# An attention and mixture-of-experts layer on one core: another order at the end, in one residual, in the front norms, and in the low parts of the weights

## The chip, the cores and the metric

One Trainium2 chip, one core. The metric is device microseconds of one execution, the median of the runs of a kernel. The engines are named as in the profile: PE (TensorE matmul), PEld (its weight load), DVE (VectorE), ACT (ScalarE), POOL (GpSimd), SP (SyncE, which here only issues DMAs).

## What is computed

x is 1024 tokens of 256 features, float32. Attention has 16 heads of 128 with 4 key and value heads, then a feed-forward layer with 2 shared experts and 32 routed ones of which each token takes 6:

```python
q, k, v = heads(x @ wq.T), heads(x @ wk.T), heads(x @ wv.T)
q, k = rmsnorm(q, q_gamma), rmsnorm(k, k_gamma)
attn = 50 * tanh(q @ k.T * SCALE / 50)
attn = softmax(where(causal, -inf, attn))
x = layernorm(x + (attn @ v) @ wo.T)
shared = mean of 2 experts relu(x @ w1 + b1) @ w2 + b2
gates  = top 6 of softmax(x @ router_w + router_b), normalised
routed = sum over e of gates[:, e] * (relu(x @ rw1[e] + rb1[e]) @ rw2[e] + rb2[e])
x = layernorm(x + ...)      # here of shared + routed, with x added through PSUM
```

## The kernel before

**Three matmuls for one.** Each operand of most products is split into a high part (rounded to the type that PE takes at full rate, `_hi`, a copy) and a low part (`_lo`, a subtraction on DVE), and a product is the three passes hi·hi, lo·hi and hi·lo. So before nearly every group of matmuls something has to be split: a copy on ACT or DVE, then a subtraction on DVE. The five programs are written out by hand, one a time per engine, each in a fixed order; semaphores (`x.wait_ge`, `then_inc`) tie them together. An engine never passes an instruction that waits.

**Attention.** The tokens stand in two halves of 512 (`b` = 0, 1), each with a bank of PSUM. Heads are numbered `h`, in groups of four (`g, hg = divmod(h, 4)`) that share keys. A head has five steps (`i` = 0 to 4, `n = 5h + i`): scores, tanh and exp on ACT, and weighing the values. Beside them DVE adds up the probabilities (`add`), splits them (`prob_lo_part`, for steps 1, 3 and 4), and adds the projected output of the head before to the residual: `residual(h, b, half)` is two operations that read a bank of PSUM (`early_ps` for b = 0, `late_ps` for b = 1) and add to `res`. A half of b is two tiles of 128 tokens. The next use of `early_ps` is the projection of the queries of head h + 2 in PE's `early`, and it waits for `res_added` of `residual(h - 2, 0, 1)`.

**Norms of queries and keys.** The sum of squares of a unit (a query head or a key head) is turned by PE, reduced by DVE (`square_sum`, `variance`), raised to the power -1/2 by POOL (`q_rinv`), written to DRAM by SP and read back as a broadcast to all partitions into `rinv_all` (two DMAs), which DVE's `normalise` multiplies in. Units are numbered t: t = 0 to 5 are those of the front (key heads have j = -4 to -1; t = 3, 4, 5 are j = -3, -2, -1), t = 6 is query head 2, t = 7 query head 3. `rinv_all` is a single tile, so the broadcast of unit t waits until `normalise` of unit t - 1 has read it.

**Feed-forward.** The routed experts are laid side by side in 44 steps of 128 hidden rows over all 1024 tokens, steps 2 to 45. Steps 4 to 43 run in a hardware loop. A step's slot is `s = step % 2`. In a step:
- PE `up(step)`: 12 matmuls; then `down(step - 2)`: 12 matmuls.
- ACT `relu(step)`, then `hi(step - 1)` (copies the gated values).
- DVE `hidden_step`: `split_w2(step)` (w2_hi, w2_lo; waits for `down(step - 2)`), the gate (`gated = hidden * gatesT`), `split_w1(step + 2)` (waits for `up(step)`), and `hidden_lo(step)` (waits for `hi(step)`).
`down(step)` waits for `hidden_lo(step)`, `up(step)` for `split_w1(step)`.

**End.** Step 44 is `hidden_step` without `split_w1`, so its gate stands behind `split_w2(44)`. Step 45 is written in halves. On PE `down_ahead(d, b)` is step 44, `down_last(b)` step 45, `turn_result(b)` the transposes for the last norm. Then DVE takes statistics of four tiles, POOL the power and the shift, ACT normalises tiles 0 to 5 and DVE tiles 6 and 7, and three DMAs store the result: tiles 0 to 3, 6 and 7 (SP), 4 and 5 (ACT).

Of the kernel before, what the change touches and what calls it, by code (L numbers as in the profile page):

```python
# [110 lines left out]
UNITS = FRONT + tuple(range(2, H))  # L111

SPREAD = 2

FRONT_PAIR = (0, 1, 2, 1, 2, 0)
FRONT_BEFORE = (None, None, None, 1, 2, 0)
# [78 lines left out]
def f32(ap):  # L195
    return ap.bitcast(F32)
# [6 lines left out]
def layer(nc, dram):  # L203
    with ExitStack() as ctx:
# [82 lines left out]
        def rinv_of(t, b):  # L287

            if t < SPREAD:
                return late_ps if b else early_ps  # L290
            return rinv_all[:, b * QB:(b + 1) * QB]

        x_in = [signal(f"x_in{b}", unit=16) for b in range(NB)]
        gammas_in, res_in = signal("gammas_in", unit=16), signal("res_in", unit=16)
# [145 lines left out]
        def _(sp):  # L440
# [17 lines left out]

            for t in range(SPREAD, len(UNITS)):
                if UNITS[t] == -KVH + 1:  # L460
                    load_wq(1)
                if UNITS[t] == 2:
                    load_wo(1)
                g, hg = divmod(UNITS[t] - 2, G)
                if g >= 0 and hg == 2 and g + 2 < KVH:
                    load_wq(g + 2)
                elif g >= 1 and hg == 0 and g + 1 < KVH:
                    load_wo(g + 1)
                u = t - SPREAD
                sp.wait_ge(q_rinv_done.sem, q_rinv_done.at(t))  # L470
                if u >= 2:
                    sp.wait_ge(rinv_in.sem, rinv_in.at(u - 2))
                sp.dma_start(dram["rinv"][u % 2].rearrange("b p i -> p b i"),
                             q_rinv[:].rearrange("p (b i) -> p b i", b=NB)).then_inc(rinv_out.sem, 16)
                sp.wait_ge(rinv_out.sem, rinv_out.at(u))
                if u >= 1:
                    sp.wait_ge(q_normed.sem, q_normed.at(NB * (t - 1) + 1))
                sp.dma_start(rinv_all[:], dram["rinv"][u % 2].rearrange("b p i -> (b p i)").partition_broadcast(P)
                             ).then_inc(rinv_in.sem, 16)


# [429 lines left out]
        def _(dve):  # L911
# [101 lines left out]
            def o_lo(p):  # L1013
                h, b = divmod(p, NB)
                cols = slice(b * QB, (b + 1) * QB)
                dve.wait_ge(o_hi_done.sem, o_hi_done.at(p))
                nc.vector.tensor_tensor(oT_lo[:, h % 2, cols], o_ps[b], f32(oT_hi[:, h % 2, cols]),
                                        ALU.subtract).then_inc(o_split.sem, 1)

# [66 lines left out]
            for b in range(NB):  # L1086
                q_lo(1, b)
            front_variance(4)
            if is_parted(0):
                prob_lo_part(0)  # L1090
            front_variance(5)
            for n in range(STEPS - NSTEP):
                h, i = divmod(n, NSTEP)
                g, hg = divmod(h, G)

                if i == 0:
                    if h == 0:
                        norm_both(-3)
                    if h >= 1:
                        add(n - 1, 0)  # L1100
                    if 2 <= h + 1 < H:
                        normalise(h + 1, 0)
                    if h >= 1:
                        add(n - 1, 1)
                    if h == H - 2:
                        o_lo(NB * (h - 1) + 1)
                        prob_lo_part(n + 1)
                    if 2 <= h + 1 < H:
                        normalise(h + 1, 1)
                    if h >= 1:  # L1110
                        add(n - 1, 2)
                    if 1 <= h < H - 2:
                        o_lo(NB * (h - 1) + 1)
                    add(n, 0, 1)
                    if h < H - 2 and is_parted(n + 1):
                        prob_lo_part(n + 1)
                    add(n, 2)
                if i == 1:
                    if 2 <= h + 1 < H:
                        q_lo(h + 1, 0)  # L1120
                    add(n)
                    if is_parted(n + 1):
                        prob_lo_part(n + 1)
                    if n == 1:
                        wo_lo_part(0)
                        norm_both(-2)
                    if g + 1 < KVH and hg == 1:
                        k_lo(g + 1, 1)
                    if h + 2 < H:
                        square_sum(nth(h + 2), 0, early_ps)  # L1130
                    if 2 <= h + 1 < H:
                        q_lo(h + 1, 1)
                if i == 2:
# [30 lines left out]
                if i == 4:  # L1164
                    if h == H - 2:
                        mask(n + 2)
                    sum_keys(h, 0)
                    if h >= 1:
                        residual(h - 1, 1, 1)
                    inverse_sum(h, 0)  # L1170
                    if is_parted(n + 1):
                        prob_lo_part(n + 1)
                    if h >= 1:
                        residual(h - 1, 0, 1)
                    if g + 1 < KVH and hg == 0:
                        k_lo(g + 1, 0)
                    if g + 1 < KVH and hg == 2:
                        v_lo_part(g + 1)
                    if g + 1 < KVH and hg == 3:
                        wo_lo_part(g + 1)  # L1180
# [55 lines left out]

            def gate_hidden(g, step):
                s = step % 2
                split_w2(g, step)
                if step == NWHOLE:  # L1240
                    dve.wait_ge(gates_copied.sem, gates_copied.at(1))
                dve.wait_ge(relu_done.sem, relu_done.value(g, routed_event(step)))
# [5 lines left out]
                nc.vector.tensor_tensor(h_lo[:, s, :], gated[:, s, :], f32(h_hi[:, s, :]), ALU.subtract).then_inc(h_split.sem, 1)  # L1248

            def hidden_step(g, step):  # L1250
                gate_hidden(g, step)
                if step + 2 < NSTEPS:
                    split_w1(g, step + 2)
                hidden_lo(g, step)

            def whole_lo(step, b):
# [87 lines left out]
            with dve.Fori(0, ROUNDS) as g:  # L1344
                hidden_step(g, FIRST)
                hidden_step(g, FIRST + 1)
            for step in range(LAST, NSTEPS - 1):
                hidden_step(0, step)
            step, s = NSTEPS - 1, (NSTEPS - 1) % 2
            dve.wait_ge(relu_done.sem, relu_done.value(0, routed_event(step)))  # L1350
            dve.wait_ge(downed.sem, downed.value(0, routed_event(step - 2)))
            for b in range(NB):
                cols = slice(b * QB, (b + 1) * QB)
                nc.vector.tensor_tensor(gated[:, s, cols], hidden[:, s, cols], gatesT[:, cols],
                                        ALU.mult).then_inc(last_gated.sem, 1)
            split_w2(0, step)
            for b in range(NB):
                cols = slice(b * QB, (b + 1) * QB)
# [1 line left out]
                nc.vector.tensor_tensor(h_lo[:, s, cols], gated[:, s, cols], f32(h_hi[:, s, cols]),  # L1360
                                        ALU.subtract).then_inc(last_split.sem, 1)


            for b in range(NB):
                dve.wait_ge(last_downed.sem, last_downed.value(0, DC * b))
                nc.vector.tensor_scalar(outT[:, 0, b * QB:(b + 1) * QB], yT[0][b], shared_b2_mean[:, 0:1], None,
                                        ALU.add).then_inc(y_by_dve.sem, 1)
                statistics(1, b)
            normalise(1, result)

        @block.tensor
        def _(pe):
# [414 lines left out]
                down(0, step)  # L1787

            pe.wait_ge(h_split.sem, h_split.value(0, routed_event(NSTEPS - 2)))
            for d in range(DC):  # L1790
                down_ahead(d, 0)
            down_last(0)
            for d in range(DC):
                down_ahead(d, 1)
            turn_result(0)
            down_last(1)
            turn_result(1)


def laid_out(inputs):  # L1800
# [51 lines left out]
```

## Time and profile before

| what | value |
|---|---|
| median of 3 runs (lowest, highest) | 659.22 us (658.83, 659.5) |
| profiled execution, its own time | 658.4 us |
| its span, first to last instruction | 656.6 us |
| PE busy | 638.3 us, 97% |
| DVE busy | 498.6 us, 76% |
| ACT busy | 411.6 us, 63% |
| POOL busy | 84.8 us, 13% |
| mean granted PE clock | 0.998 of full speed |

The time of an execution is 1.8 us over its span. PE is busy nearly always, so what a wait is worth is seen only where PE stops. In a timeline a row gives the start, the length, and in brackets the idle time ahead of it and what ended it. The lengths of matmuls overlap: in a row of them the starts tell the pace.

### The profile page before, as it was taken

What the parts mean: (1) busy time and instruction counts of PE and PEld (TensorE: products, weight loads), DVE (VectorE), ACT (ScalarE), POOL (GpSimd) and SP (SyncE); (2) the same over time, 40 slices, a digit from 0 to 9 for tenths busy, and PEclk for the clock granted to TensorE, in tenths of its full rate; (3) what the DMA queues carried; (4) which work ended last, traced back from release to release, by engine and by line L of the source; (5) the groups of instructions that cost most, each with busy time, mean ns of one, the idle gap of its engine ahead of it and who ended that gap; (6) DMA issues with size and microseconds to landing.
All of it is one profiled execution on the core that took longest, in us unless ns stands there. A gap on an engine that the chain in (4) does not pass through costs nothing.

```text
span 656.6 us, 10137 instructions
## 1 busy us (share of the span) xinstructions
PE 638.3 (97%) x3198; PEld 525.1 (80%) x3198; DVE 498.6 (76%) x971; ACT 411.6 (63%) x511; POOL 84.8 (13%) x118
## 2 busy tenths in 40 slices
PE   8999999999999999999999999999999999999984
PEld 6887888888888888888888667888888888888863
DVE  4557889889988899888899986666666666666655
ACT  7599898779887797878867464333333333333333
POOL 1232202221122201222021310000000000000001
PEclk9999999999999999999999999999999999999999
DMA  7123121110211111110120101111111111111101
GB/s 256 10 92 94 33 65 35 33 40 25 66 33 33 33 34 33 32 29 7 33 83 1 33 8 32 49 48 48 48 48 48 48 47 46 44 48 46 46 18 64
DMA packets 25605, 30.72 MB, mean 47 GB/s; under 512 B 7392, under 2 KB 21856, under 8 KB 25568
## 3 DMA queue, kind: packets, MB, share of 16 engines
q1 hardware_dynamic: 25008, 29.86, 15.0%
q8 instruction: 19, 0.31, 0.2%
q10 hardware_dynamic: 560, 0.39, 0.2%
q14 instruction: 18, 0.15, 0.1%
HBM read 29.13 MB, written 1.12 MB: 46 GB/s over the span
## 4 chain that ended last, share of the span: by engine, by line
PE 85%; DVE 7%; issue 3%; ACT 2%; POOL 1%; DMA 1%; DVEq 0%; POOLq 0%; ACTq 0%; SPq 0%
PE psum_attn L1380 62%; PE psum_attn L1651 18%; PE psum_attn L1426 4%; DVE res L1043 1%; DVE prob_sum L999 1%; ACT prob_hi L700 1%; DVE key_sum L1023 1%; DVE stats L1209 1%; DVE prob_lo L913 1%; DMA rinv_all<-rinv 1%; PE psum_attn L1376 0%; POOL rstd L575 0%; ACT k_norm L801 0%; DVE prob L1243 0%; ACT qT_hi L857 0%
## 5 line engine op out<-in xcount | busy, mean ns | idle before, releaser
L848 ACT ACTIVATE capped<-psum_attn,b 128x1024 f32<-128x1024 f32 x44 | 49.1, 1117 | 148.6 <-PE psum_attn L1380 148.6
L1248 DVE TENSOR_TENSOR qT_lo<-prob,qT_hi 128x1024 fp32r<-128x1024 f32 x43 | 52.7, 1225 | 76.5 <-ACT qT_hi L857 76.5
L1380 PE MATMUL psum_attn<-x_hi,wq_hi 128*128 128x512 f32 x244 | 100.3, 411 | 1.6 <-DVE res L1043 0.7
L1380 PE MATMUL psum_attn<-x_lo,wq_hi 128*128 128x512 f32 x244 | 95.5, 391 | 0.0
L1380 PE MATMUL psum_attn<-x_hi,wq_lo 128*128 128x512 f32 x244 | 95.3, 391 | 0.0
L668 ACT ACTIVATE capped<-psum_attn 128x1024 f32<-128x1024 f32 (+1 forms) x80 | 74.7, 933 | 7.2 <-PE psum_attn L1380 7.2
L690 ACT ACTIVATE prob<-capped 128x1024 f32<-128x1024 f32 (+1 forms) x80 | 77.5, 969 | 2.2 <-DVE prob_sum L1008 2.0
L1651 PE MATMUL psum_attn<-qT_hi,wq_hi 128*128 128x512 f32 x184 | 73.2, 398 | 3.0 <-DVE qT_lo L1248 1.6
L1651 PE MATMUL psum_attn<-qT_lo,wq_hi 128*128 128x512 f32 x184 | 72.7, 395 | 0.0
L1651 PE MATMUL psum_attn<-qT_hi,wq_lo 128*128 128x512 f32 x184 | 72.5, 394 | 0.0
L1380 PE MATMUL psum_attn<-qT_hi,kT_hi 128*128 128x512 f32 (+1 forms) x192 | 68.6, 357 | 0.8 <-ACT capped L668 0.8
L700 ACT ACTIVATE prob_hi<-prob 128x1024 fp32r<-128x1024 f32 (+1 forms) x44 | 45.2, 1026 | 37.5 <-PE psum_attn L1380 36.6
L1380 PE MATMUL psum_attn<-qT_hi,kT_lo 128*128 128x512 f32 (+1 forms) x192 | 66.6, 347 | 0.0
L1380 PE MATMUL psum_attn<-qT_lo,kT_hi 128*128 128x512 f32 (+1 forms) x192 | 66.3, 346 | 0.0
L999 DVE TENSOR_TENSOR prob_sum<-prob_sum,prob 128x512 f32<-128x512 f32 (+3 forms) x129 | 65.0, 505 | 0.3
L1043 DVE SCALAR_TENSOR_TENSOR res<-psum_attn,inv_sum,res 128x256 f32<-128x256 f32 x128 | 55.2, 474 | 7.4 <-PE psum_attn L1380 7.0
L1380 PE MATMUL psum_attn<-prob,v_all 128*128 128x512 f32 (+3 forms) x208 | 59.6, 410 | 0.0
L1380 PEld LDWEIGHTS psum_attn<-x_hi,wq_hi 128*128 128x128 f32 x244 | 45.8, 188 | 15.3 <-DVE res L1043 2.0
L913 DVE TENSOR_TENSOR prob_lo<-prob,prob_hi 128x1024 fp32r<-128x1024 f32 (+1 forms) x44 | 51.8, 1178 | 7.2 <-ACT prob_hi L700 7.2
L533 POOL TENSOR_TENSOR q_rinv<-q_var,minus_half 128x8 f32<-128x8 f32 x20 | 46.4, 2319 | 84.0 <-DVE q_var L926 74.7
L1380 PEld LDWEIGHTS psum_attn<-x_hi,wq_lo 128*128 128x128 f32 x244 | 45.9, 188 | 10.9
L1380 PEld LDWEIGHTS psum_attn<-x_lo,wq_hi 128*128 128x128 f32 x244 | 45.8, 188 | 10.0
(169 smaller groups left out, 1322.5 us busy)
## 6 DMA issues: line engine op xcount, KB each, us to landing
wq_raw<-in_w SPq DMA_DIRECT2D x92, 128.0 KB, 2.0
rinv_all<-rinv SPq DMA_DIRECT2D x18, 512.0 KB, 4.0
wq_raw<-in_wq SPq DMA_DIRECT2D x4, 512.0 KB, 4.8
wo_raw<-in_wo SPq DMA_DIRECT2D x4, 512.0 KB, 4.4
prob_sum<-in_xT SPq DMA_DIRECT2D x2, 512.0 KB, 4.5
res<-in_x SPq DMA_DIRECT2D x1, 1024.0 KB, 10.1
capped<-in_wkv SPq DMA_DIRECT2D x1, 512.0 KB, 6.7
out_x<-v_all SPq DMA_DIRECT2D x1, 512.0 KB, 2.9
```

What stands on the lines that cost most here:

```text
L533: nc.gpsimd.tensor_tensor(q_rinv[:], q_var[:], minus_half[:], ALU.pow).then_inc(q_rinv_done.sem, 1)
L668: nc.scalar.activation(capped[:, n % 3, 0:w], score_ps[n % 2][:, 0:w], ACT.Tanh, scale=SCALE / CAP).then_inc(tanh_done.sem, 1)
L690: nc.scalar.activation(prob[:, n % 3, 0:w], capped[:, n % 3, 0:w], ACT.Exp, scale=CAP).then_inc(exp_done.sem, 1)
L700: nc.scalar.activation(prob_hi[:, first:w], prob[:, n % 3, first:w], ACT.Copy).then_inc(prob_hi_done.sem, 1)
L848: nc.scalar.activation(hidden[:, s, :], slot[s], ACT.Relu, bias=bias).then_inc(relu_done.sem, 1)
L913: return nc.vector.tensor_tensor(out, whole, f32(hi), ALU.subtract)
L999: op = nc.vector.tensor_tensor(to, to, one, ALU.add)
L1043: last = nc.vector.scalar_tensor_tensor(out=res[:, i, :], in0=bank[:, k * D:(k + 1) * D], scalar=inv_sum[:, h % 2, i:i + 1], in1=res[:, i, ...
L1248: nc.vector.tensor_tensor(h_lo[:, s, :], gated[:, s, :], f32(h_hi[:, s, :]), ALU.subtract).then_inc(h_split.sem, 1)
L1380: mm = nc.tensor.matmul(out, stationary, moving, start=first and j == 0, stop=final and j == len(passes) - 1, skip_group_check=True)
L1426: mm = nc.tensor.transpose(out[:, i * P:(i + 1) * P], rows[:, i * P:(i + 1) * P], ident[:])
L1651: mm = nc.tensor.matmul(yT[d][b], stationary, moving, start=False, stop=False, skip_group_check=True)
```

## The change

- The reciprocals of units t = 3 and t = 5 go to a second tile (`oT_lo[:, 1, :]`, idle until head 1), so a broadcast waits only for the last reader of its own tile. Two of the front's norms stand later in DVE's order: unit 3 behind the splitting of step 1's probabilities, unit 4 behind the first sum of squares of query head 2. The move of `front_variance(5)` changes nothing, as step 0 isn't split.
- In heads with hg = 1 or 2, `residual(h - 1, 0, 1)` goes ahead of `residual(h - 1, 1, 1)`; the reciprocal of the key sums comes behind both.
- In `hidden_step`, `split_w1(step + 2)` goes ahead of the gate.
- At the end both gates (44 and 45) go ahead of `split_w2(44)`; on PE both banks' `down_ahead`, then both `down_last`, then both `turn_result`; on DVE both bias additions, then both statistics.

```diff
+OTHER_RINV = (3, 5)
...
+        def rinv_tile(t):
+            return f32(oT_lo[:, 1, :]) if t in OTHER_RINV else rinv_all[:]
+
+        def rinv_before(t):
+            if t in OTHER_RINV:
+                return t - 2 if t - 2 in OTHER_RINV else None
+            earlier = [k for k in range(SPREAD, t) if k not in OTHER_RINV]
+            return earlier[-1] if earlier else None
...
                 sp.wait_ge(rinv_out.sem, rinv_out.at(u))
-                if u >= 1:
-                    sp.wait_ge(q_normed.sem, q_normed.at(NB * (t - 1) + 1))
-                sp.dma_start(rinv_all[:], dram["rinv"][u % 2]...
+                if rinv_before(t) is not None:
+                    sp.wait_ge(q_normed.sem, q_normed.at(NB * rinv_before(t) + 1))
+                sp.dma_start(rinv_tile(t), dram["rinv"][u % 2]...
...
                 if i == 0:
-                    if h == 0:
-                        norm_both(-3)
...
                         prob_lo_part(n + 1)
+                    if h == 0:
+                        norm_both(-3)
                     add(n, 2)
...
                         wo_lo_part(0)
-                        norm_both(-2)
...
                         square_sum(nth(h + 2), 0, early_ps)
+                    if h == 0:
+                        norm_both(-2)
...
                     sum_keys(h, 0)
+                    if h >= 1 and hg in (1, 2):
+                        residual(h - 1, 0, 1)
                     if h >= 1:
                         residual(h - 1, 1, 1)
                     inverse_sum(h, 0)
+                    if h >= 1 and not hg in (1, 2):
+                        residual(h - 1, 0, 1)
                     if is_parted(n + 1):
                         prob_lo_part(n + 1)
-                    if h >= 1:
-                        residual(h - 1, 0, 1)
...
             def gate_hidden(g, step):
                 s = step % 2
-                split_w2(g, step)
...
             def hidden_step(g, step):
+                split_w2(g, step)
+                split_w1(g, step + 2)
                 gate_hidden(g, step)
-                if step + 2 < NSTEPS:
-                    split_w1(g, step + 2)
                 hidden_lo(g, step)
...
-            for step in range(LAST, NSTEPS - 1):
-                hidden_step(0, step)
+            dve.wait_ge(h_split.sem, h_split.value(0, routed_event(LAST - 2)))
+            gate_hidden(0, LAST)
...
-            dve.wait_ge(downed.sem, downed.value(0, routed_event(step - 2)))
+            dve.wait_ge(h_split.sem, h_split.value(0, routed_event(LAST - 1)))
...
+            split_w2(0, LAST)
+            hidden_lo(0, LAST)
             split_w2(0, step)
...
             for b in range(NB):
                 dve.wait_ge(last_downed.sem, last_downed.value(0, DC * b))
                 nc.vector.tensor_scalar(outT[:, 0, b * QB:(b + 1) * QB], yT[0][b], ...
+            for b in range(NB):
                 statistics(1, b)
...
-            for d in range(DC):
-                down_ahead(d, 0)
-            down_last(0)
-            for d in range(DC):
-                down_ahead(d, 1)
-            turn_result(0)
-            down_last(1)
-            turn_result(1)
+            for b in range(NB):
+                for d in range(DC):
+                    down_ahead(d, b)
+            for b in range(NB):
+                down_last(b)
+            for b in range(NB):
+                turn_result(b)
```

DVE in head 1 (hg = 1), step 4, before. The two pairs on `res` are (b = 1, half 1) and then (b = 0, half 1):

```order
L913 TENSOR_TENSOR wq_lo<-wq_raw,wq_hi 128x512
L1023 TENSOR_REDUCE key_sum<-psum_attn 128x4
L1043 SCALAR_TENSOR_TENSOR res<-psum_attn,inv_sum,res 128x256 x2
L1029 RECIPROCAL inv_sum<-key_sum 128x4
L1043 SCALAR_TENSOR_TENSOR res<-psum_attn,inv_sum,res 128x256 x2
L999 TENSOR_TENSOR prob_sum<-prob_sum,prob 128x512
```

The same place in the changed kernel:

```order
L925 TENSOR_TENSOR wq_lo<-wq_raw,wq_hi 128x512
L1038 TENSOR_REDUCE key_sum<-psum_attn 128x4
L1058 SCALAR_TENSOR_TENSOR res<-psum_attn,inv_sum,res 128x256 x4
L1044 RECIPROCAL inv_sum<-key_sum 128x4
L1011 TENSOR_TENSOR prob_sum<-prob_sum,prob 128x512
```

The four operations stand together, the two of b = 0 first, and nothing else moved there. DVE behind the loop, before, from the splitting of w2 of step 44 (`wq_hi`, `wq_lo` hold the weights here; `prob` the gated values, `qT_lo` their low part, `capped` the hidden values):

```order
L1233 CAST wq_hi<-wq_raw 128x256
L1235 TENSOR_TENSOR wq_lo<-wq_raw,wq_hi 128x256
L1243 TENSOR_TENSOR prob<-capped 128x1024
L1248 TENSOR_TENSOR qT_lo<-prob,qT_hi 128x1024
L1354 TENSOR_TENSOR prob<-capped 128x512 x2
L1233 CAST wq_hi<-wq_raw 128x256
L1235 TENSOR_TENSOR wq_lo<-wq_raw,wq_hi 128x256
L1360 TENSOR_TENSOR qT_lo<-prob,qT_hi 128x512 x2
L1366 TENSOR_SCALAR prob_sum<-psum_attn,shared_b_mean 128x512
L1209 BN_STATS stats<-psum_attn 128x6 x4
```

And in the changed kernel, from the gate of step 44:

```order
L1261 TENSOR_TENSOR prob<-capped 128x1024
L1373 TENSOR_TENSOR prob<-capped 128x512 x2
L1252 CAST wq_hi<-wq_raw 128x256
L1254 TENSOR_TENSOR wq_lo<-wq_raw,wq_hi 128x256
L1266 TENSOR_TENSOR qT_lo<-prob,qT_hi 128x1024
L1252 CAST wq_hi<-wq_raw 128x256
L1254 TENSOR_TENSOR wq_lo<-wq_raw,wq_hi 128x256
L1381 TENSOR_TENSOR qT_lo<-prob,qT_hi 128x512 x2
L1386 TENSOR_SCALAR prob_sum<-psum_attn,shared_b_mean 128x512 x2
L1228 BN_STATS stats<-psum_attn 128x6 x4
```

The gates of both steps now stand ahead of the two splittings of w2, and both bias additions ahead of the first statistics.

## Rows read from the trace of the kernel before

**Rows 1.** The page's busy time by engine: us, share of the span, instructions.
```profile
PE 638.3 (97%) x3198; PEld 525.1 (80%) x3198; DVE 498.6 (76%) x971; ACT 411.6 (63%) x511; POOL 84.8 (13%) x118
```

**Rows 2.** The chain that ended last (start us, us, what): heads, a feed-forward step.
```profile
157.02 1.40 PE psum_attn L1380 x6
...
178.35 1.40 PE psum_attn L1380 x6
...
199.19 1.40 PE psum_attn L1380 x6
...
618.04 2.79 PE psum_attn L1651 x12
```

**Rows 3.** Timeline of PE at head 2: start, us, line, shape, [idle before <-releaser].
```profile
87.76 0.50 PE L1380 MATMUL psum_attn<-x_hi,wq_hi 128*128 128x512 f32 x1 [0.23 <-DVE res L1043]
```

**Rows 4.** Timeline of DVE at the same place.
```profile
86.86 0.84 DVE L1043 SCALAR_TENSOR_TENSOR res<-psum_attn,inv_sum,res 128x256 f32<-128x256 f32 x2
```

**Rows 5.** Timeline of SP, from 58 us: reciprocals out, broadcast back.
```profile
60.64 0.37 SPq L473 DMA_DIRECT2D rinv<-q_rinv  x1
64.88 0.32 SPq L478 DMA_DIRECT2D rinv_all<-rinv  x1
```

**Rows 6.** Timeline of DVE ahead of that broadcast and behind it.
```profile
56.88 0.69 DVE L919 TENSOR_REDUCE q_sum<-psum_attn 128x4 f32<-128x512 f32 x1 [1.76 <-PE psum_attn L1426]
...
68.57 0.69 DVE L939 TENSOR_TENSOR q_norm<-q_raw,rinv_all 128x512 f32<-128x512 f32 x1 [1.77 <-DMA rinv_all<-rinv]
...
71.66 1.22 DVE L913 TENSOR_TENSOR prob_lo<-prob,prob_hi 128x1024 fp32r<-128x1024 f32 x1
```

**Rows 7.** Timeline of PE right behind it.
```profile
72.93 0.50 PE L1380 MATMUL psum_attn<-prob_hi,v_hi 128*128 128x512 f32 x1 [0.27 <-DVE prob_lo L913]
```

**Rows 8.** Timeline of DVE in a loop step, and its wait near the end.
```profile
616.55 1.22 DVE L1243 TENSOR_TENSOR prob<-capped 128x1024 f32<-128x1024 f32 x1
...
620.35 1.23 DVE L1248 TENSOR_TENSOR qT_lo<-prob,qT_hi 128x1024 fp32r<-128x1024 f32 x1 [1.91 <-ACT qT_hi L857]
...
635.53 0.29 DVE L1233 CAST wq_hi<-wq_raw 128x256 fp32r<-128x256 f32 x1 [3.09 <-PE psum_attn L1651]
...
636.21 1.22 DVE L1243 TENSOR_TENSOR prob<-capped 128x1024 f32<-128x1024 f32 x1
```

**Rows 9.** Timeline of ACT in the same loop step.
```profile
619.26 1.05 ACT L857 ACTIVATE qT_hi<-prob 128x1024 fp32r<-128x1024 f32 x1
```

**Rows 10.** Timeline of PE, the last 30 us: first matmul behind each stop.
```profile
629.63 0.47 PE L1380 MATMUL psum_attn<-x_hi,wq_hi 128*128 128x512 f32 x1 [0.55 <-DVE wq_lo L1057]
...
639.83 0.50 PE L1651 MATMUL psum_attn<-qT_hi,wq_hi 128*128 128x512 f32 x1 [1.60 <-DVE qT_lo L1248]
...
642.30 0.51 PE L1651 MATMUL psum_attn<-qT_hi,wq_hi 128*128 128x512 f32 x1 [0.80 <-DVE qT_lo L1360]
...
645.98 0.48 PE L1651 MATMUL psum_attn<-qT_hi,wq_hi 128*128 128x512 f32 x1
...
648.56 1.06 PE L1631 MATMUL psum_attn<-ident,prob_sum 128*128 128x128 f32 x8 [0.95 <-ACT prob_sum L901]
```

**Rows 11.** Timeline of DVE, the last statistics.
```profile
649.22 1.42 DVE L1209 BATCH_NORM_STATS2 stats<-psum_attn 128x6 f32<-128x256 f32 x4 [0.77 <-PE psum_attn L1631]
```

**Rows 12.** Timeline of POOL: the power in the first and second norm.
```profile
370.52 1.45 POOL L575 TENSOR_TENSOR rstd<-ln_var_eps,minus_half 128x4 f32<-128x4 f32 x1 [3.44 <-DVE ln_var_eps L1214]
...
651.21 1.01 POOL L575 TENSOR_TENSOR rstd<-ln_var_eps,minus_half 128x4 f32<-128x4 f32 x1 [2.11 <-DVE ln_var_eps L1214]
```

**Rows 13.** Timeline of ACT, the last normalisations.
```profile
649.13 1.93 ACT L801 ACTIVATE v_all<-psum_attn,norm_shift,rstd 128x256 f32<-128x256 f32 x4 [0.65 <-POOL norm_shift L580]
652.52 1.02 ACT L801 ACTIVATE v_all<-psum_attn,norm_shift,rstd 128x256 f32<-128x256 f32 x2 [1.46 <-POOL norm_shift L580]
```

**Rows 14.** DMA issues of the result: engine, count, KB each, median us to landing.
```profile
out_x<-v_all SPq DMA_DIRECT2D x1, 512.0 KB, 2.9
...
out_x<-v_all SPq DMA_DIRECT2D x1, 256.0 KB, 2.2
```

More of the change, by code:

```diff
@@ L290, in rinv_of @@
                 return late_ps if b else early_ps
-            return rinv_all[:, b * QB:(b + 1) * QB]
+            return rinv_tile(t)[:, b * QB:(b + 1) * QB]
+        def rinv_tile(t):
[5 more added lines that the diff above has]
+            return earlier[-1] if earlier else None
         x_in = [signal(f"x_in{b}", unit=16) for b in range(NB)]
@@ L475, in _ @@
                 sp.wait_ge(rinv_out.sem, rinv_out.at(u))
-                if u >= 1:
-                    sp.wait_ge(q_normed.sem, q_normed.at(NB * (t - 1) + 1))
-                sp.dma_start(rinv_all[:], dram["rinv"][u % 2].rearrange("b p i -> (b p i)").partition_broadcast(P)
+                if rinv_before(t) is not None:
+                    sp.wait_ge(q_normed.sem, q_normed.at(NB * rinv_before(t) + 1))
+                sp.dma_start(rinv_tile(t), dram["rinv"][u % 2].rearrange("b p i -> (b p i)").partition_broadcast(P)
                              ).then_inc(rinv_in.sem, 16)
@@ L1016, in o_lo @@
                 dve.wait_ge(o_hi_done.sem, o_hi_done.at(p))
+                if h == 1:
+                    dve.wait_ge(q_normed.sem, q_normed.at(NB * OTHER_RINV[-1] + 1))
                 nc.vector.tensor_tensor(oT_lo[:, h % 2, cols], o_ps[b], f32(oT_hi[:, h % 2, cols]),
@@ L1088, in _ @@
             front_variance(4)
+            front_variance(5)
             if is_parted(0):
                 prob_lo_part(0)
-            front_variance(5)
             for n in range(STEPS - NSTEP):
```

## The prediction

> **What bounds the kernel now.** I read the page's busy times first: PE is busy 638.3 of 656.6 us [rows 1], so all stops of PE together, start and end of the program included, are 18.3 us, and no change of order can win more. DVE at 76% and ACT at 63% matter only where PE waits for them. Next the chain that ended last: it is PE nearly all the way, and gives two rulers. From head to head the same six matmuls come after 20.84 us (178.35 to 199.19), but after 21.33 us from 157.02 to 178.35 [rows 2]; and in the feed-forward loop 12 matmuls of 512 columns take 2.79 us (2.73 in the other half of a step, so 5.52 a step), 0.23 each [rows 2]. Then PE's timeline, for every start that comes late against that pace, and DVE's, ACT's and SP's timelines around those.
>
> PE stops at four kinds of places that the change touches. In heads 2, 6 and 10 it waits for a residual before it projects queries (one of the three stands in [rows 3]). At 72.93 us it waits for the low part of the probabilities [rows 7]. Before step 45, before step 44's `down` and before step 45's it waits for low parts: 0.55, 1.60 and 0.80 us idle [rows 10]. And behind the last `down` it waits 0.95 us for ACT before the last transposes [rows 10]. In the loop it never waits.
>
> **What a stop costs.** The wait in [rows 3] is 0.23 us idle, but the head with it is 21.33 - 20.84 = 0.49 us longer [rows 2]. So a stop costs its idle time plus about 0.26 us until the stream is dense again. I use that 0.26 for each stop.
>
> **The residual.** Before, the pair for b = 0 starts at 86.86 us and takes 0.84 [rows 4], so it ends at 87.70 and PE starts at 87.76 [rows 3]. It stood behind the pair for b = 1 (another 0.84) and the reciprocal (some 0.1). Put first it ends about 0.9 us earlier, at 86.8, and PE wanted it at 87.76 - 0.23 = 87.53: no wait is left. What is late instead is the pair for b = 1, now done at 87.7; it frees the other bank, which PE uses only after the projection that started at 87.76 (six matmuls, 1.4 us) and the weighing behind it: 1.4 us of cover at least. The reciprocal is 0.9 us later, and its reader is the next head's residual, many us away. Step 0 of a head is not split, so no `prob_lo_part` is queued behind the pair. Heads with hg = 2 have no such wait now and gain nothing. 3 x 0.49 = **1.5 us**.
>
> **The front.** Before, the reciprocals of unit 6 are sent out at 60.64 us, but the broadcast back is issued only at 64.88 [rows 5], when DVE has read `rinv_all` for unit 5; DVE then sits idle 1.77 us until 68.57 [rows 6]. Between them stand normalise, additions and a low part; `prob_lo` starts at 71.66 [rows 6], and PE starts on it at 72.93, after 0.27 idle [rows 7]. Now unit 5 reads the other tile, so the broadcast waits only for the first DMA. The trace doesn't show when that DMA lands. It takes more than nothing and hardly longer than the broadcast, 68.57 - 64.88 = 3.7 us [rows 5, 6]; I take 2.3, as its 4 KB are nearest to the small store of 2.2 [rows 14]. So the broadcast is issued at about 63.0 (64.3 by the upper bound) with its data at 66.7 (68.0). DVE is free at 68.57 - 1.77 = 66.8, so its queue moves up by 1.8 us, or by 0.6. PE lacks 0.27, and either will do: 0.27 + 0.26 = **0.5 us**. The moved norms (two pairs of 0.69 us operations) cost nothing: unit 3's pair stood in DVE's idle time and now stands behind `prob_lo` of step 1, in front of the 1.76 us that DVE sits idle before unit 6's second sum of squares [rows 6]; 1.2 of that is used up. Were that cover gone, `prob_lo` of step 3 and PE behind it would be late by what exceeds it. The larger stop in the front, 1.1 us at 63 us, comes from PE, ACT and DVE handing one buffer round and stays.
>
> **The loop.** Before, the gate starts at 616.55 and takes 1.22 us, ACT copies the gated values from 619.26 (behind its relu, which waits for PE), and DVE takes the low part at 620.35 after 1.91 idle [rows 8, 9]. With a w1 splitting (a cast and a subtraction, 636.21 - 635.53 = 0.68 us as for w2 [rows 8]) ahead of the gate, the gate ends at 616.55 + 0.68 + 1.22 = 618.45, still 0.8 before ACT wants it. The low part comes at the same moment, only DVE's idle time moves: **0** in 40 steps. If the gate came later than ACT's turn, DVE and ACT would be a ring: 0.68 + 0.68 + 1.22 + 1.05 + 1.23 and 0.1 for handing over, 4.96 us, against PE's 5.52. It fits.
>
> **The end.** w1 of step 45 is now split ahead of the gate of step 43, 1.2 us earlier, where PE lacked 0.55 [rows 10]: that stop goes (0.55 + 0.26), and everything on PE behind it is 0.8 earlier. Before, the gate of step 44 stood behind `split_w2(44)`, which sat 3.09 us idle until 635.53, when `down(42)` was done [rows 8]; the gate ran at 636.21, ACT's copy and the low part after it, and PE started at 639.83, 1.60 late [rows 10]. Now both gates run while DVE would have sat idle, and the copy starts when `down(42)` is done: 635.53 - 0.8 = 634.7. Copy 1.05, low part 1.23 and 0.1 for the handovers end at 637.1; PE arrives at 639.83 - 1.60 - 0.26 - 0.8 = 637.2. It is just in time, and I leave 0.1 us of the stop. Step 45's parts have a whole `down_ahead` of both banks (2.8 us) as cover, instead of one (1.4): that stop (0.80 + 0.26) goes too. Sum of the stops: 0.81 + 1.86 + 1.06 - 0.1 = 3.6 us.
>
> Behind them the order is new, so I compare from the start of `down_last(0)` to the last statistics, and take out of before the 6 matmuls of `down_ahead` that now stand ahead of it. Before: 649.22 - 642.30 = 6.92 us [rows 10, 11], less 1.4: 5.5. Now: 12 matmuls, 2.8; 0.65 from there to the first statistics, as from 648.56 to 649.22 [rows 10, 11]; then the statistics of b = 0 with what follows them (1.42 and about 0.45) before those of b = 1: 5.3. A gain of **0.2 us**: the 0.95 stop goes, but DVE must do both statistics in a row. From the last statistics to ACT's last pair are 652.52 - 649.22 = 3.3 us [rows 11, 13], the same as before; ACT's four tiles of b = 0 (1.93) [rows 13] start 1.9 earlier and end just as the last pair may start.
>
> The three stores now leave within 1 us instead of 2.5. A store of 512 KB takes 2.9 us and one of 256 KB 2.2 [rows 14], so 256 KB more cost some 0.7 and 1 MB issued as one would take 4.3: then the last landing is bound by the first issue and comes 0.7 us late. The other bound is 0. I take **0.4 lost**. By the Trainium skill (DMA: Bandwidth & Descriptors, "Anatomy of one DMA") a transfer costs about 2.0 us plus its bytes at 436 GB/s; by that estimate 1 MB takes 4.4 us and 0.8 us of the gain would be lost.
>
> **Sum.** 1.5 + 0.5 + 0 + 3.6 + 0.2 - 0.4 = 5.4 us. The profiled execution goes from a span of 656.6 to 651.2 and from 658.4 to 653.0 us. The median of the runs, 659.22, is 0.8 above the profiled one, so I forecast **653.8 us** for the median. A measurement of this kernel can tell about 0.2%, 1.3 us, from no change.
>
> **Rivals.**
> - *The end pays by half.* For it: at step 44 I have 0.1 us in hand, and a copy, a bias addition or a wait that I take as parallel may be serial. Against it: every operation has a row. With 1 to 2 us less: 654.8 to 655.8. Chance 0.14.
> - *POOL's power is slow and the last normalisations wait.* The power of b = 0 now runs beside DVE's statistics of b = 1. POOL took 1.45 us beside DVE's additions and 1.01 with DVE idle [rows 12]; with 1.45, ACT's four tiles and the last pair are 0.44 later: 654.2. By the Trainium skill (SBUF — State Buffer, "SBUF: two separate sides") POOL and DVE lock each other out only where DVE's operation has two SBUF inputs or is in a two-port mode; the statistics read PSUM, so 1.01 would stay, and the sum too. The two rows are in line with that, as the additions have two SBUF inputs. Chance 0.08.
> - *Heads and front don't pay*, because another operation is late by the same amount. Against it: I find 0.7 us in hand at the residual and 1 at the front. 655.8. Chance 0.07.
> - *The changed loop is slower than before.* If DVE's and ACT's ring, 4.96 us by rows, took more than 5.52, each of 40 steps would lose the difference; from 5.52 + 5.4 / 40 = 5.66 us on the whole change is slower. At 5.75 it costs 9.2: 663. That asks 0.8 us beyond the rows, say w1 not landed when it is split; its load is issued a whole step ahead. Chance 0.04.
> - *Nothing is won at the end*, since the waits just move to the last transposes and stores: 657.2. Chance 0.03.
>
> The forecast keeps 0.64, with a range of its own of 652.9 to 654.6 (DMA loss 0 to 0.7, the stop at step 44 0 to 0.4, median 0.3 either way). For 8 in 10 I reach into the cases above it: 652.6 to 655.8. Faster by over 0.2%: 0.92; within: 0.03; slower: 0.05.
>
> **What would show it.** In the new profile: no wait for `res` in heads 2, 6 and 10; the broadcast for unit 6 issued near 63 us; loop steps at 5.52 with DVE's idle time still near 1.9; no PE stop before step 45's `up`, at most 0.3 before step 44's `down`; the last statistics 5.3 us after `down_last` starts. I am wrong if PE waits in the loop, or a new stop of over 1 us stands behind the last `down`.

## The result and the profile after

The changed kernel takes 655.72 us (median of 5 runs, 654.88 to 655.86), the kernel before 659.22 (658.43 to 659.91, 5 runs). The ratio is 0.9945, 95% interval 0.9933 to 0.9958: 3.5 us won, where 5.4 were forecast. The forecast was 653.8 in a range of 652.6 to 655.8, so the time is in the range, 0.1 us below its upper end, and 1.9 us of the forecast gain are missing. The profiled execution took 655.58 us, with a span of 653.8. TensorE's mean granted clock was 0.996 of full speed, 0.998 before.

The page's busy times (us, share of the span, instructions):

```profile
PE 637.8 (98%) x3198; PEld 525.8 (80%) x3198; DVE 499.0 (76%) x971; ACT 411.7 (63%) x511; POOL 84.8 (13%) x118
```

The work of the engines is the same within 0.7 us of busy time [rows 1]; what changed is when PE stands still. The chain that ended last (start, us, what), at the places of [rows 2] and at the end:

```profile
157.14 1.40 PE psum_attn L1401 x6
...
178.42 1.40 PE psum_attn L1401 x6
...
199.26 1.40 PE psum_attn L1401 x6
...
618.15 2.79 PE psum_attn L1672 x12
...
631.93 11.17 PE psum_attn L1672 x48
643.57 1.43 DVE stats L1228 x4
```

The loop's step is 5.52 us as before. The 48 matmuls of the `down`s of steps 42 to 45 run without a stop to the last transposes: the stops before 639.83, 642.30 and 648.56 in [rows 10] are gone, and so is the one before 629.63. But the head that was 21.33 us long is still 21.28, where 20.84 was forecast. PE and DVE there, timelines (start, us, line, shape, [idle before <-releaser]):

```profile
87.31 0.39 PE L1401 MATMUL psum_attn<-qT_lo,kT_hi 128*128 128x512 f32 x1
87.87 0.50 PE L1401 MATMUL psum_attn<-x_hi,wq_hi 128*128 128x512 f32 x1 [0.17 <-DVE res L1058]
```
```profile
86.17 1.65 DVE L1058 SCALAR_TENSOR_TENSOR res<-psum_attn,inv_sum,res 128x256 f32<-128x256 f32 x4
87.73 0.17 DVE L1044 RECIPROCAL inv_sum<-key_sum 128x4 f32<-128x4 f32 x1
```

The four operations of the two residuals now run in a row. The pair for b = 0 was done at about 86.17 + 0.84 = 87.01 (its length as in [rows 4]), and PE wanted it at 87.87 - 0.17 = 87.70. Yet PE started at 87.87, right behind the end of the *fourth* operation, 86.17 + 1.65 = 87.82. The order of the work was changed, and PE went on waiting for the last of it.

In the front, SP's timeline (as [rows 5]), then DVE's and PE's (as [rows 6, 7]):

```profile
61.36 0.37 SPq L485 DMA_DIRECT2D rinv<-q_rinv  x1
63.92 0.32 SPq L490 DMA_DIRECT2D rinv_all<-rinv  x1
```
```profile
67.48 0.69 DVE L951 TENSOR_TENSOR q_norm<-q_raw,rinv_all 128x512 f32<-128x512 f32 x1
...
70.56 1.22 DVE L925 TENSOR_TENSOR prob_lo<-prob,prob_hi 128x1024 fp32r<-128x1024 f32 x1
```
```profile
73.12 0.48 PE L1401 MATMUL psum_attn<-prob_hi,v_hi 128*128 128x512 f32 x1
```

The broadcast goes out 2.56 us behind the first transfer instead of 4.24, DVE no longer sits idle ahead of `q_norm`, and PE takes `prob_hi` without a wait. In the loop (DVE, ACT, as [rows 8, 9]) everything stands 0.11 us later in this profile; against that the gate is 0.67 us later, behind the two splittings, and the low part where it stood, with the same 1.91 us idle ahead of it:

```profile
617.33 1.22 DVE L1261 TENSOR_TENSOR prob<-capped 128x1024 f32<-128x1024 f32 x1
620.46 1.23 DVE L1266 TENSOR_TENSOR qT_lo<-prob,qT_hi 128x1024 fp32r<-128x1024 f32 x1 [1.91 <-ACT qT_hi L869]
```
```profile
619.38 1.05 ACT L869 ACTIVATE qT_hi<-prob 128x1024 fp32r<-128x1024 f32 x1
```

DVE at the end: both gates (632.49, 633.62) run where it had sat idle, the low part of step 44 follows ACT's copy, and the two statistics stand in a row:

```profile
632.49 1.22 DVE L1261 TENSOR_TENSOR prob<-capped 128x1024 f32<-128x1024 f32 x1
633.62 1.29 DVE L1373 TENSOR_TENSOR prob<-capped 128x512 f32<-128x512 f32 x2
...
635.91 1.23 DVE L1266 TENSOR_TENSOR qT_lo<-prob,qT_hi 128x1024 fp32r<-128x1024 f32 x1 [0.33 <-ACT qT_hi L869]
...
643.57 1.43 DVE L1228 BATCH_NORM_STATS2 stats<-psum_attn 128x6 f32<-128x256 f32 x4 [0.38 <-PE psum_attn L1652]
...
645.45 1.42 DVE L1228 BATCH_NORM_STATS2 stats<-psum_attn 128x6 f32<-128x256 f32 x4
```

The last statistics start 3.77 us earlier than in [rows 11], and 5.30 us after `down_last` starts on PE, as forecast:

```profile
640.15 0.39 PE L1672 MATMUL psum_attn<-qT_hi,wq_hi 128*128 128x512 f32 x1
```

POOL's two powers and ACT's last work (as [rows 12, 13]), and the stores by DMA issue (us from issue to landing, as [rows 14]):

```profile
645.55 1.01 POOL L587 TENSOR_TENSOR rstd<-ln_var_eps,minus_half 128x4 f32<-128x4 f32 x1 [261.69 <-DVE ln_var_eps L1233]
...
647.44 1.01 POOL L587 TENSOR_TENSOR rstd<-ln_var_eps,minus_half 128x4 f32<-128x4 f32 x1 [0.59 <-DVE ln_var_eps L1233]
```
```profile
646.88 2.90 ACT L813 ACTIVATE v_all<-psum_attn,norm_shift,rstd 128x256 f32<-128x256 f32 x6 [2.90 <-POOL norm_shift L592]
649.81 0.41 ACTq L919 DMA_DIRECT2D out_x<-v_all  x1
```
```profile
out_x<-v_all SPq DMA_DIRECT2D x1, 512.0 KB, 3.0
out_x<-v_all SPq DMA_DIRECT2D x1, 256.0 KB, 3.4
out_x<-v_all ACTq DMA_DIRECT2D x1, 256.0 KB, 3.5
```

In the kernel before, the last store went out and landed so:

```profile
653.57 0.41 ACTq L907 DMA_DIRECT2D out_x<-v_all  x1
```
```profile
out_x<-v_all ACTq DMA_DIRECT2D x1, 256.0 KB, 2.6
```

It is issued 3.76 us earlier now, but the span is only 2.8 shorter: from that issue to the end it is 4.0 us now and was 3.0.

### The profile page after: what moved, and what is told of

It reads as the page before. It is cut to its first block, busy times and chain, and to the rows that moved or that the text cites. A ratio compares the mean times of both kernels' runs of the same rounds, so it can differ in the third digit from the quotient of the medians.

```text
span 653.8 us, 10099 instructions
## 1 busy us (share of the span) xinstructions
PE 637.8 (98%) x3198; PEld 525.8 (80%) x3198; DVE 499.0 (76%) x971; ACT 411.7 (63%) x511; POOL 84.8 (13%) x118
## 4 chain that ended last, share of the span: by engine, by line
PE 89%; DVE 6%; ACT 2%; issue 2%; POOL 1%; DVEq 0%; ACTq 0%; POOLq 0%
PE psum_attn L1401 64%; PE psum_attn L1672 19%; PE psum_attn L1447 4%; DVE res L1058 2%; DVE prob_sum L1011 1%; ACT prob_hi L712 1%; DVE key_sum L1038 1%; DVE stats L1228 1%; POOL rstd L587 1%; DVE prob_lo L925 1%; PE psum_attn L1397 1%; ACT v_all L813 0%; ACT k_norm L813 0%; DVE wq_lo L925 0%; PE psum_attn L1465 0%
```

## The experiments

**Theory A**: PE waits for a count of residuals, not for the one that it needs, so the three stops of the heads stay; the rest of the miss is the stores' bytes, which are on their way together. **Rivals**: the missing time lies in the front, or in the order at the end; or the late end is a cost of each store, whatever its bytes. Ratios are to the kernel before, measured on the same chip.

**Only the residual moved** (the kernel before with this alone):

```diff
                     sum_keys(h, 0)
+                    if h >= 1 and hg in (1, 2):
+                        residual(h - 1, 0, 1)
                     if h >= 1:
                         residual(h - 1, 1, 1)
                     inverse_sum(h, 0)
+                    if h >= 1 and not hg in (1, 2):
+                        residual(h - 1, 0, 1)
                     if is_parted(n + 1):
                         prob_lo_part(n + 1)
-                    if h >= 1:
-                        residual(h - 1, 0, 1)
```

> The kernel before with the swapped residual alone. By theory A (PE still waits for the fourth increment, which only loses the reciprocal ahead of it) the three stops shrink from 0.23 to 0.17 us and 0.2 us are won in all, no difference to be measured: 659.0 against 659.2. By my prediction's own step, all three stops go and it is 1.5 us faster: 657.7.

658.53 us (11 runs), ratio 0.9996, interval 0.9987 to 1.0005. The stop is there, in PE's timeline:

```profile
87.89 0.50 PE L1383 MATMUL psum_attn<-x_hi,wq_hi 128*128 128x512 f32 x1 [0.18 <-DVE res L1043]
```

The forecast 1.5 us would be a ratio of 0.9977, outside the interval. The move alone does next to nothing.

**The count mended** (the changed kernel; every wait on `res_added` asks `res_event`). The count follows `OUT_ORDER = ((1, 0), (0, 0), (1, 1), (0, 1))`, in which (b = 0, half 1) is fourth, whichever was done first:

```diff
+def res_event(h, b, half):
+    if h < H - 2 and half == 1 and (h + 1) % G in (1, 2):
+        return len(OUT_ORDER) * h + (3 if b else 2)
+    return out_event(h, b, half)
...
-                        pe.wait_ge(res_added.sem, res_added.at(out_event(h - 2, 0, 1)))
+                        pe.wait_ge(res_added.sem, res_added.at(res_event(h - 2, 0, 1)))
...
```

> The changed kernel, with one thing more: in the heads whose residual was swapped, PE waits for the pair that frees its own bank (count 3 of 4 on the semaphore res_added) instead of for the fourth increment. Theory A (the semaphore counts, so swapping two pairs on DVE left PE waiting for both): the stops of 0.17 us in heads 2, 6 and 10 go, each with 0.26 us of restart, and the kernel is 3 x 0.43 = 1.3 us faster than the changed kernel: about 654.4 us where that has 655.7. Theory B (the first pair itself is done too late for PE, or the stop is from something else): the stops stay near 0.17 us and the time stays at 655.7.

654.8 us (5 runs), ratio 0.9926, 0.9912 to 0.9939. PE does not stop between the scores and the projection (their starts are 0.24 apart, against 0.23 in a dense stream):

```profile
88.05 0.40 PE L1408 MATMUL psum_attn<-qT_lo,kT_hi 128*128 128x512 f32 x1
88.29 0.40 PE L1408 MATMUL psum_attn<-x_hi,wq_hi 128*128 128x512 f32 x1
```

**Both again, side by side on one chip**, as this profile began 0.75 us later than the changed kernel's.

> The changed kernel with the residual of (0, 1) counted where it stands, once more beside the changed kernel itself. By theory A (PE waited for a count, and three stops of 0.17 us and what each costs after it, 0.26, go with it): 1.2 us under the changed kernel, as its profile had it from 77.8 to 361.5 us; not less than 0.7. If only the idle time that the three rows show is won, 0.5. Its start, 13.47 us in its first profile, is expected elsewhere if the pace of the start differs by execution; with a start at 12.0 the span is 651.8.

> The changed kernel once more, on the same chip and in the same rounds as the one with the count alone, so that the two medians stand side by side. Its first query squares started at 12.72 us. In seven other profiles they started at 12.0 to 13.5, with the second place at 12.0, 12.7, 13.0, 13.2, 13.2 and 13.5, without it at 12.0, 12.2, 12.2 and 12.9. If the pace of the start differs by execution, the same code may start anywhere from 12.0 to 13.5, and the span is 653.8 less 12.72 plus the new start, within 0.3; if it belongs to the code, it is 12.7 again. Median as before, 655.7 within 0.5.

Count mended: 654.48 us (653.62 to 654.95), ratio 0.993, 0.9917 to 0.9944. Changed kernel: 655.19 (654.77 to 655.64), ratio 0.9942, 0.9929 to 0.9956. The medians are 0.7 us apart; over all ten runs of each, 654.64 and 655.53, it is 0.9. The two profiles now begin alike (first query squares at 12.10 and 12.03), and their spans are 651.8 and 653.0: 1.2 us. The chain of the kernel with the count mended:

```profile
156.05 1.40 PE psum_attn L1408 x6
176.90 1.40 PE psum_attn L1408 x6
197.74 1.40 PE psum_attn L1408 x6
```

The head is 20.85 us long, against 21.27 in the changed kernel's second profile (156.49 to 177.76) and 21.28 in its first. Three times 0.42 is 1.3. The profiles settle the cause; the medians alone, with overlapping intervals, would not.

**Only the front** (before, with the second place, its waits and the moved norms):

```diff
+OTHER_RINV = (3, 5)
...
-                if u >= 1:
-                    sp.wait_ge(q_normed.sem, q_normed.at(NB * (t - 1) + 1))
-                sp.dma_start(rinv_all[:], dram["rinv"][u % 2].rearrange("b p i -> (b p i)").partition_broadcast(P)
+                if rinv_before(t) is not None:
+                    sp.wait_ge(q_normed.sem, q_normed.at(NB * rinv_before(t) + 1))
+                sp.dma_start(rinv_tile(t), dram["rinv"][u % 2].rearrange("b p i -> (b p i)").partition_broadcast(P)
...
```

> The kernel before with the second place for the reciprocals and the moved norms alone. The stop before the low part in head 1 (0.27 us idle) goes and 0.5 us are won: 658.7 against 659.2. The rival: the first microseconds of this program are slower too, as the changed kernel's profile has its weight loads at 5 to 7 us at half the pace, 0.76 us late; if the new order or tile brings that, it shows here, and nothing is won.

658.67 us (11 runs), ratio 0.9992, 0.9983 to 1.0002: too little for the runs to tell. **The same with the norms where they stood**:

> The kernel before with the second place for the broadcast alone, the norms of the first units left where they stood; one look at its front. By the prediction's step: the broadcast for unit 6 is issued near 61.4 instead of 64.9 us, and the stop of 0.27 us before the matmul at 72.93 goes, whatever order the norms have; the matmuls at 77 us come 0.5 us earlier relative to the first query squares. The rival: the broadcast's place and the norms' order belong together, and with the norms at their old places a stop of about 0.3 us stays. The first query squares started at 12.0 to 12.2 us in three kernels without the second place and at 12.7 to 13.5 in three with it: if the second place has a part in that, they start at 12.7 or later here; if it differs by execution, they may as well start at 12.0 to 12.2.

One run, 658.74 us. SP's timeline in it:

```profile
61.64 0.37 SPq L485 DMA_DIRECT2D rinv<-q_rinv  x1
64.14 0.32 SPq L490 DMA_DIRECT2D rinv_all<-rinv  x1
```

There is no stop behind it, as PE's timeline in the same run has it:

```profile
73.41 0.48 PE L1395 MATMUL psum_attn<-prob_hi,v_hi 128*128 128x512 f32 x1
```

The absolute time of 64.14 is not the expected 61.4 and could not be: the first transfer itself goes out at 61.64, and 2.50 us is what it takes (I wrote the wrong one of the two into the expectation). I compare from the first query squares to the weighing behind the stop, since that leaves out how the program began. Before, that weighing is

```profile
76.87 1.03 PE L1380 MATMUL psum_attn<-prob,v_all 128*128 128x256 f32 x4
```

and the first query squares start at 11.96, so 64.91 us; in the three other kernels without the second place 64.83, 64.64 and 64.72; with it, in eight profiles, 64.30 to 64.36. So the second place gives 0.3 to 0.6 us, and the order of the norms has no measurable part in it (one profile without the new order, 64.31).

**Only the loop and the end** (before, with the pieces of the change's diff from `gate_hidden` on):

> The kernel before with the new order of the loop and of the end alone. PE's stops before step 45's up and before both downs go, the last statistics start 3.8 us earlier, and the three stores, issued within 1 us, give 1.0 of it back: 2.8 to 2.9 us faster, 656.4 against 659.2. If the stores give nothing back, 3.8: 655.4. If the start of 0.76 us lateness belongs to this part, it shows in this profile at 5 to 7 us.

656.62 us (5 runs), ratio 0.9963, 0.995 to 0.9977. The last statistics start at 645.35 us. Its last store landed later than in any other profile, after 4.2 us, and its span ends 4.6 behind that issue (649.69):

```profile
out_x<-v_all ACTq DMA_DIRECT2D x1, 256.0 KB, 4.2
```

So its profile shows 2.3 us won of a span of 656.6, where the last statistics are 3.9 earlier. Why this one landing took so long stays open. **Of it, only the low part of w1**, ahead of the gate:

```diff
             def gate_hidden(g, step):
                 s = step % 2
-                split_w2(g, step)
...
             def hidden_step(g, step):
+                split_w2(g, step)
+                if step + 2 < NSTEPS:
+                    split_w1(g, step + 2)
                 gate_hidden(g, step)
-                if step + 2 < NSTEPS:
-                    split_w1(g, step + 2)
                 hidden_lo(g, step)
```

> The kernel before with one part alone: the low part of w1 is taken ahead of the gate in every step of the loop. Theory A, by the steps of the prediction: the loop stays at 5.52 us a step; the stop of 0.55 us before step 45's up goes, PE is 0.8 us earlier behind it, and the gate of step 44 still stands behind the low part of w2, so the stops of 1.60 and 0.80 before the two downs stay as they are and the whole end comes 0.8 us earlier: 659.1 less 0.8, 658.3, and of the 3.5 to 3.8 us at the end about 3 belong to the new order of gates behind the loop. Theory B, the order in the loop carries the gain and the rest only follows: the stops before the two downs shrink as well, and 656 to 657 results. Theory C, the stop before down(44) is set by DVE's chain from down(42), and down(42) is earlier by the same 0.8, or the stop grows by 0.8 and nothing is won: 659.1.

658.27 us (10 runs), ratio 0.9992, 0.9983 to 1.0002. PE's stops near the end, first matmul behind each:

```profile
639.73 0.50 PE L1651 MATMUL psum_attn<-qT_hi,wq_hi 128*128 128x512 f32 x1 [1.59 <-DVE qT_lo L1247]
...
642.20 0.50 PE L1651 MATMUL psum_attn<-qT_hi,wq_hi 128*128 128x512 f32 x1 [0.80 <-DVE qT_lo L1360]
...
648.45 1.06 PE L1631 MATMUL psum_attn<-ident,prob_sum 128*128 128x128 f32 x8 [0.93 <-ACT prob_sum L901]
```

The stop of 0.55 is gone, the three others are as in [rows 10]. From the weighing in the front (77.61) to the last store (653.47) it is 575.86 us, before 653.57 - 76.87 = 576.70: 0.84 won, as theory A had it (0.55 + 0.26). By subtraction the other 3.0 us of the end belong to the gates ahead of `split_w2(44)` and the order of the `down`s; no run tells these two apart.

**Without the first store** (changed kernel; tiles 0 to 3 are not stored):

```diff
             sp.wait_ge(normed[1][0].sem, normed[1][0].value(0, HALF - 1))
-            sp.dma_start(out[:, 0:HALF, :], result[:, 0:HALF, :]).then_inc(stored.sem, 16)
...
-            sp.wait_ge(stored.sem, stored.value(0, 2))
+            sp.wait_ge(stored.sem, stored.value(0, 1))
```

> The changed kernel without its first store of 512 KB: tiles 0 to 3 of b = 1's rows are computed and not stored, so that the last two stores of 256 KB each run with only one another beside them. Theory A, the stores overlap: in the changed kernel the three leave within 1.0 us and land 3.0, 3.4 and 3.5 us after their issue, where the kernel before had 2.9, 2.2 and 2.6; without the first the last lands after about 2.6 us and the span ends about 3.1 us after the last issue instead of 4.0: 0.9 us less, 654.8 in the runs. Theory B, what makes the end late is not the first store's bytes (the last two, 0.3 us apart, slow each other, or it is a cost of the program's end): the last landing stays at 3.4 or more, and the time at 655.7 within 0.3.

654.69 us (4 runs), ratio 0.9932, 0.9916 to 0.9947. The last store's issue and the landings:

```profile
650.25 0.41 ACTq L918 DMA_DIRECT2D out_x<-v_all  x1
```
```profile
out_x<-v_all SPq DMA_DIRECT2D x1, 256.0 KB, 2.2
out_x<-v_all ACTq DMA_DIRECT2D x1, 256.0 KB, 2.7
```

The span ends 653.3 - 650.25 = 3.05 us behind that issue, as in the kernel before, and not 4.0. So the 512 KB that are still on their way when the other two leave cost 0.95 us.

**The first store in two halves** (with the count mended), the first as soon as two tiles are there:

```diff
-            sp.wait_ge(normed[1][0].sem, normed[1][0].value(0, HALF - 1))
-            sp.dma_start(out[:, 0:HALF, :], result[:, 0:HALF, :]).then_inc(stored.sem, 16)
+            for first in (0, 2):
+                sp.wait_ge(normed[1][0].sem, normed[1][0].value(0, first + 1))
+                sp.dma_start(out[:, first:first + 2, :], result[:, first:first + 2, :]).then_inc(stored.sem, 16)
...
-            sp.wait_ge(stored.sem, stored.value(0, 2))
+            sp.wait_ge(stored.sem, stored.value(0, 3))
```

> The changed kernel with the residual of (0, 1) counted where it stands now, and with its first store of 512 KB sent as two of 256 KB, the first of them as soon as two tiles are normalised. The four stores' bytes are as before, so this moves 256 KB out of the last microsecond. Theory A, the stores' bytes are the limit at the end: the last landing comes 0.4 to 0.7 us after its issue sooner than the 3.5 us of the changed kernel, about 2.9, and the time is 654.8 (the kernel with the count alone) less 0.5: 654.3. Theory B, each store costs its fixed part, whatever its bytes: with one more of them nothing is won or 0.1 lost, 654.8 to 655.0.

653.44 us (652.75 to 653.91, 5 runs), ratio 0.9916, 0.9903 to 0.993: faster than the kernel before, and at the edge of what the runs can tell from the changed kernel (0.9933 to 0.9958, and 0.9929 to 0.9956). Against the kernel with the count mended alone (0.9912 to 0.9939) the intervals overlap; there the profile decides. ACT's last store goes out at 647.81 and lands after 2.7 us:

```profile
647.81 0.41 ACTq L927 DMA_DIRECT2D out_x<-v_all  x1
```
```profile
out_x<-v_all SPq DMA_DIRECT2D x3, 256.0 KB, 2.2
out_x<-v_all ACTq DMA_DIRECT2D x1, 256.0 KB, 2.7
```

The span of 651.0 ends 3.2 us behind the last issue: 0.75 us of the lost 0.95 come back, more than the expected 0.5, as half of the 512 KB leave 0.9 us earlier (645.93 - 643.46 = 2.47 us behind the last statistics; with one store it was 648.35 - 644.97 = 3.38) and the added store itself costs nothing that shows. A cost of each store, whatever its bytes, would have made it later, not earlier.

## Why the prediction missed by 1.9 us

The time lies in the stated range, 652.6 to 655.8, but not in the forecast's own, 652.9 to 654.6. The stated range had been widened to take in cases in which other terms fell short, and none of them names what fell short here. So that the range held is in part luck. Of the signs that were named, "no wait for `res` in heads 2, 6, 10" failed and the others came: no stop in the loop, none before step 45's `up` or step 44's `down`, 5.3 us behind the start of `down_last`.

The changed kernel's second profile begins as that of before (12.03 and 11.96), so its terms can be read off without the difference of the start; its last store is issued here:

```profile
649.05 0.41 ACTq L919 DMA_DIRECT2D out_x<-v_all  x1
```

In the first profile, whose last store is issued at 649.81, the first one is issued here:

```profile
648.84 0.40 SPq L521 DMA_DIRECT2D out_x<-v_all  x1
```

- **The residual: forecast 1.5, measured 0.2.** This step failed: "Put first it ends about 0.9 us earlier, at 86.8, and PE wanted it at 87.76 - 0.23 = 87.53: no wait is left." The pair did end some 0.9 earlier, counted from where PE wanted it. The second half does not follow from it: PE waits for the semaphore to reach a number, and the number was that of the fourth residual. Moving work behind a counting semaphore moves only who raises the count. The stop shrank only from 0.23 to 0.17, as the reciprocal no longer stands between the pairs, and each of the three heads by 0.05 (21.33 to 21.28). My figure for the worth of the stop, 0.49 a head, was near: with the count mended each of the three heads lost 0.42.
- **The stores: forecast 0.4 lost, measured 0.9 to 1.0.** Mis-sized. I had both bounds, 0 and 0.7, and took a value between. (The 0.7 comes out as 4.3 less the 1.0 between the issues, against the 2.6 of ACT's store before, a row that stands above and not in [rows 14].) The upper bound was the mechanism: the last landing hangs on the first issue. 1 MB from its first issue, 648.84, at my 4.3 us would land at 653.1; it landed at 649.81 + 3.5 = 653.3, 4.5 us behind the first issue, and so it did in four profiles. In that of the end alone it was 5.2, and 1.6 us were lost. By the Trainium skill (DMA: Bandwidth & Descriptors, "Anatomy of one DMA — SWDGE (gpsimd) path") the estimate was 4.4 us and 0.8 lost. That fit is for transfers sent by way of gpsimd, and these leave from SP and ACT. Four of the five profiles come within 0.1 us of the 4.4; for one store alone the same estimate gives 2.6 us for 256 KB and 3.2 for 512 KB, where the rows have 2.2 and 2.6, and 2.9. The rows decide, and the near hit at 1 MB is not shown to be more than that.
- **The front: forecast 0.5, measured 0.3 to 0.6.** Right, and for the reason given. The transfer out takes 2.5 us (2.3 assumed).
- **The loop: forecast 0, measured 0.** Right: same step, same idle time of DVE, with the gate 0.67 later.
- **The end: stops 3.6 and tail 0.2 forecast, 3.9 measured.** In the second profile the last store leaves 653.57 - 649.05 = 4.5 us earlier, of which 0.6 are won ahead of the loop (the matmul at 361.89 stands at 361.29). The 0.1 us of a stop that was left at step 44 did not come: no stop there at all.
- **The rivals.** That the end pays by half, or nothing, fell. So did the slow power: POOL's power beside DVE's statistics of b = 1 took 1.01 us. By the Trainium skill (SBUF — State Buffer, "SBUF: two separate sides") DVE and POOL lock each other out only where DVE's operation is in a two-port mode or has two SBUF inputs. These statistics read PSUM, and the 1.01 us agree. "Heads and front don't pay" came half true, at 655.8, though for none of the reasons that I weighed: no other operation was late.

Sum: 0.2 + 0.5 + 0 + 3.9 - 0.9 = 3.7 us; the second profile gives 656.6 - 653.0 = 3.6, and the medians 3.5 and 4.1. The two misses, 1.3 and 0.5, less the 0.1 by which the end gave more, are the 1.7 us between this and 5.4.

## What to carry to other kernels

When an operation is moved ahead of its neighbour, look up what its reader's wait compares: with one counter for several results the reader wakes at a number, and a move inside that number wins nothing until the number is changed too. When work at the end is pulled together, its stores collide: count the bytes from the first issue of those that overlap, and send the early tiles in a store of their own. And compare profiles from a point behind the start, as the start can differ by more than the thing measured.

## What the runs showed that I had not expected

**The start's pace differs from one execution to the next.** The two profiles of the same changed kernel, PE's timeline, first and second:

```profile
5.04 4.41 PE L1401 MATMUL psum_attn<-prob_sum,k_norm 128*128 128x512 f32 x8
```
```profile
5.05 3.70 PE L1401 MATMUL psum_attn<-prob_sum,k_norm 128*128 128x512 f32 x8
```

and PE's weight loads in the same stretch:

```profile
6.06 0.34 PEld L1401 LDWEIGHTS psum_attn<-prob_sum,k_norm 128*128 128x128 f32 x1 [0.52 <-issue]
```
```profile
5.59 0.19 PEld L1401 LDWEIGHTS psum_attn<-prob_sum,k_norm 128*128 128x128 f32 x1 [0.24 <-issue]
```

A load takes 0.34 us instead of 0.19, with 0.52 us idle ahead of it instead of 0.24, for the first 1 to 3 us behind 5 us; the granted clock is 1.00 in both. The first query squares then start at 12.0 to 13.5 us, over twelve profiles of ten kernels. Of the first six profiles only the three with the second place started at 12.7 or later, and one might have blamed it; but the kernel with only the low part of w1 moved, which has no second place, started at 12.89, and the kernel with the count mended at 13.47 once and at 12.10 once. Why the loads are slow in one execution and not in another stays open. It makes 1.4 us between two executions of the same code (13.47 and 12.10), about the spread of the runs of the kernel before, and it hides effects as small as the front's unless it is taken out.
